# Turning y by DMA instead of on TensorE, with a new order of the maxima and inverses and two PSUM buffers for o

### What is the reference?

```
def reference(x, cond, weights, w1, w2):      # x 128x32x256, weights 200x32x32, w1 1024x256, w2 256x1024, f32
    y = einsum('bct,bcd->bdt', x, weights[cond])
    h = gelu(bitlinear(y, w1))                # tanh form
    return x + bitlinear(h, w2)

def bitlinear(x, w):                          # exact value of the straight-through form
    xs = 127 / clip(max|x| over the row, 1e-5);  ws = 1 / clip(mean|w|, 1e-5)
    xq = clip(round(x * xs), -128, 127) / xs;    wq = clip(round(w * ws), -1, 1) / ws
    return xq @ wq.T
```

### What was edited?

From pair 3 on, ACT writes the rounded y as int16 into SBUF (`y_int`), SP issues a transposing DMA into `y_turned`, and DVE copies that to `y_t`. PE no longer turns those pairs. The PSUM bank `yt_ps`, which is then free, becomes the second buffer for o; tiles alternate between the two. In the DVE steps that hold a pair's maximum, the inverses of y and g go ahead of the output scales. In SP's program each turning comes ahead of the store of an earlier pair. The wait on `y_int_ready` stands twice in `turn_pair`, and `turn_issued` is incremented and not waited for.

```diff
@@ -56,6 +57,7 @@
     HALF = 512
     DIRECT = 6
     RING = 4
+    TURNED = 3
     WARM_UP = 4, 9, 2, 2
 
     x_rows = x.rearrange("b c t -> (b c) t").rearrange("(n p) t -> p n t", p=P)
@@ -114,6 +116,8 @@
         y_inv = sb("y_inv", [P, 2 * 2], F32)
         h_scale = sb("h_scale", [P, 2 * 2], F32)
         y_mag = sb("y_mag", [P, 2, 2 * D], F32)
+        y_int = sb("y_int", [P, 2, 2 * D], I16)
+        y_turned = sb("y_turned", [P, 2, 2 * D], I16)
         y_t = sb("y_t", [P, 2, 2 * D], BF16)
         g = sb("g", [P, RING, H], F32)
         g_mag = sb("g_mag", [P, RING, H], F32)
@@ -165,6 +169,9 @@
         h_scale_ready = sem("h_scale_ready")
         y_mag_ready = sem("y_mag_ready")
         yt_ps_ready = sem("yt_ps_ready")
+        y_int_ready = sem("y_int_ready")
+        y_turned_in = sem("y_turned_in")
+        turn_issued = sem("turn_issued")
         y_t_ready = sem("y_t_ready")
         h_ready = sem("h_ready")
         g_ready = sem("g_ready")
@@ -175,7 +182,7 @@
         y_max_done, y_step_done = sem("y_max_done"), sem("y_step_done")
         g_max_done, g_step_done, o_scale_done = sem("g_max_done"), sem("g_step_done"), sem("o_scale_done")
         o_ready = sem("o_ready")
-        result_ready = sem("result_ready")
+        o_free = sem("o_free")
         last_rounded, last_turned = sem("last_rounded"), sem("last_turned")
         stored = sem("stored")
 
@@ -191,6 +198,7 @@
             return rows, diag[:, 2 * part:2 * part + 2, C * j:C * j + C]
 
 
+        o_of = [o_ps, yt_ps[:, :].bitcast(F32)]
         last_sums = [y_ps, h_ps[0][:, 0:HALF], h_ps[0][:, HALF:H], h_ps[1][:, 0:HALF]]
 
         def w1_bank(n):
@@ -233,8 +241,16 @@
                     diag = mix[1][C * j:C * j + C, :].rearrange("c (k p) -> c k p", k=QUAD)
                     sp.dma_start(diag[:, DIRECT - QUAD:QUAD, C * j:C * j + C], rows).then_inc(mix_in[1], 16)
 
+            def turn_pair(pair, n):
+
+                sp.wait_ge(y_int_ready, pair + 1 - TURNED)
+                sp.wait_ge(y_int_ready, pair + 1 - TURNED)
+                sp.sem_inc(turn_issued, 1)
+                sp.dma_start_transpose(y_turned[:, n, :].rearrange("p (c q) -> p c q", q=P),
+                                       y_int[:, n, :]).then_inc(y_turned_in, 16)
+
             def store(pair):
-                sp.wait_ge(result_ready, 2 * pair + 2)
+                sp.wait_ge(o_free, 2 * pair + 2 + len(o_of))
                 sp.dma_start(out_rows[:, bass.ds(2 * pair, 2), :],
                              x_tiles[:, bass.ds(2 * pair, 2), :]).then_inc(stored, 16)
 
@@ -266,20 +282,27 @@
             sp.wait_ge(x_in, 48)
             load_x(3 * QUAD, QUAD).then_inc(x_in, 16)
             sp.wait_ge(y_ready, 4)
+            turn_pair(3, 1)
             load_mix(3, 1)
             with sp.Fori(1, QUADS // 2 - 1) as i:
                 for parity in range(2):
                     quad = 2 * i + parity
+                    turn_pair(2 * quad, 0)
                     store(2 * quad - 4)
                     sp.wait_ge(x_in, 16 * quad + 32)
                     load_x(QUAD * (quad + 2), QUAD).then_inc(x_in, 16)
+                    turn_pair(2 * quad + 1, 1)
                     store(2 * quad - 3)
                     sp.wait_ge(y_ready, 2 * quad + 2)
                     load_mix(quad + 2, parity)
-            with sp.Fori(2 * (QUADS - 4), TILES // 2 - 1) as pair:
+            for quad in range(QUADS - 2, QUADS):
+                for n in range(2):
+                    turn_pair(2 * quad + n, n)
+                    store(2 * quad - 4 + n)
+            for pair in range(TILES // 2 - 4, TILES // 2 - 1):
                 store(pair)
             for tile in (TILES - 2, TILES - 1):
-                sp.wait_ge(result_ready, tile + 1)
+                sp.wait_ge(o_free, tile + 1 + len(o_of))
                 sp.dma_start(out_rows[:, tile:tile + 1, :], x_tiles[:, tile:tile + 1, :]).then_inc(stored, 16)
             sp.wait_ge(stored, 16 * (TILES // 2 + 1))
 
@@ -348,7 +371,7 @@
             def turn_pair(pair, n):
 
                 pe.wait_ge(y_mag_ready, pair + 1)
-                if not isinstance(pair, int) or pair >= 1:
+                if pair >= 1:
                     pe.wait_ge(y_t_ready, pair)
                 for e in range(2):
                     for c in range(DK):
@@ -373,7 +396,9 @@
                         pe.wait_ge(mix_in[1], 16 * SPT)
                 else:
                     pe.wait_ge(mix_in[parity], 8 * SPT * (quad + parity))
-                if not isinstance(pair, int) or pair >= 1:
+                if not isinstance(pair, int) or pair > TURNED:
+                    pe.wait_ge(y_int_ready, pair - TURNED)
+                elif pair >= 1:
                     pe.wait_ge(y_mag_ready, pair)
                 diag = mix[parity]
                 for e in range(2):
@@ -402,7 +427,11 @@
                 else:
                     pe.wait_ge(g_mag_ready, s + 1)
                 if isinstance(s, int) and s == TILES - 2:
+                    turned = o_ps[:, :].bitcast(F16)
+                    pe.wait_ge(o_free, TILES - 5 + len(o_of))
+                elif isinstance(s, int) and s == 1:
                     turned = yt_ps
+                    pe.wait_ge(y_t_ready, TURNED)
                 else:
                     turned = gt_ps
                     if isinstance(s, int) and s == TILES - 1:
@@ -420,27 +449,22 @@
                     pe.wait_ge(last_turned, 1)
                 else:
                     pe.wait_ge(g_t_ready, s + 1)
-                sums = o_ps
+                sums = o_of[k % 2]
                 if isinstance(s, int) and s >= TILES - len(last_sums):
                     sums = last_sums[s - TILES]
-                elif not isinstance(s, int) or s >= 1:
-                    pe.wait_ge(result_ready, s)
+                else:
+                    pe.wait_ge(o_free, s + 1)
                 for c in range(HK):
                     ins = nc.tensor.matmul(sums[:, 0:D], g_t[:, k, c * P:(c + 1) * P], w2_t[:, c, :],
                                            start=(c == 0), stop=(c == HK - 1))
                 ins.then_inc(o_ready, 1)
-
-            def stage1(quad, parity, n):
-
-                turn_pair(2 * quad + n - 1, (n - 1) % 2)
-                mix_pair(quad, parity, n)
 
             def step(i, k, stage1_n=None, parity=0):
                 s = QUAD * i + k
                 up(s, k, 2 * i + k // 2)
                 down(s - 4, k)
                 if stage1_n is not None:
-                    stage1(i + 1, parity, stage1_n)
+                    mix_pair(i + 1, parity, stage1_n)
                 turn(s - 2, (k - 2) % RING)
 
             def total(at, part, start, stop):
@@ -514,7 +538,6 @@
                     for k in range(QUAD):
                         step(2 * i + 1 + parity, k, k // 2 if k % 2 == 0 else None, parity)
 
-            turn_pair(2 * QUADS - 1, 1)
             for k in range(QUAD):
                 step(QUADS - 1, k)
 
@@ -557,9 +580,13 @@
 
             def copy_pair(pair, n):
 
-                dve.wait_ge(yt_ps_ready, pair + 1)
-                nc.vector.tensor_scalar(y_t[:, n, :], yt_ps[:, 0:2 * D], -HALF_OFFSET, None,
-                                        ALU.add).then_inc(y_t_ready, 1)
+                if isinstance(pair, int) and pair < TURNED:
+                    dve.wait_ge(yt_ps_ready, pair + 1)
+                    nc.vector.tensor_scalar(y_t[:, n, :], yt_ps[:, 0:2 * D], -HALF_OFFSET, None,
+                                            ALU.add).then_inc(y_t_ready, 1)
+                else:
+                    dve.wait_ge(y_turned_in, 16 * (pair + 1 - TURNED))
+                    nc.vector.tensor_copy(y_t[:, n, :], y_turned[:, n, :]).then_inc(y_t_ready, 1)
 
             def tile_max(s, k):
                 dve.wait_ge(g_ready, s + 1)
@@ -592,10 +619,10 @@
 
                 dve.wait_ge(o_ready, s + 1)
                 dve.wait_ge(o_scale_done, s + 1)
-                sums = last_sums[s - TILES] if isinstance(s, int) and s >= TILES - len(last_sums) else o_ps
+                sums = last_sums[s - TILES] if isinstance(s, int) and s >= TILES - len(last_sums) else o_of[k % 2]
                 row = x_all[:, bass.ds(s * D, D)]
                 nc.vector.scalar_tensor_tensor(row, sums[:, 0:D], o_scale_of(s, k), row,
-                                               ALU.mult, ALU.add).then_inc(result_ready, 1)
+                                               ALU.mult, ALU.add).then_inc(o_free, 1)
 
             def weight_mean(total, mean):
 
@@ -637,15 +664,16 @@
                 tile_max(s, k)
                 copy_pair(pair - 1, 1 - n)
                 pair_max(pair, n)
+                pair_step(pair, n)
                 tile_step(s, k)
-                pair_step(pair, n)
+                pair_inv(pair, n)
+                tile_inv(s, k)
+                pair_h_scale(1 - n)
                 tile_o_scale(s, k)
-                pair_inv(pair, n)
-                pair_h_scale(1 - n)
-                tile_inv(s, k)
 
```

(14 more changed lines are left out.)

### Where does the old version spend its time?

One profiled execution on the slowest core, in us unless ns is written; L12 is line 12 of the kernel. 1 busy time (PEld: TensorE's weight loads), 2 busy tenths in 40 slices (PEclk: granted clock), 3 DMA queues, 4 the chain that ended last, 5 costly groups with the idle time before them and its releaser, 6 DMA issues.

```text
span 110.1 us, 2782 instructions
## 1 busy us (share of the span) xinstructions
PE 99.1 (90%) x825; PEld 71.8 (65%) x825; DVE 94.4 (86%) x270; ACT 83.1 (75%) x112; POOL 45.9 (42%) x56
## 2 busy tenths in 40 slices
PE   5995495957999999999999999999999997999980
PEld 1444254635777777777777777777777776677760
DVE  5268879999798989898989898989898989998880
ACT  4027977597697969796979697969796979799800
POOL 6577608344444444444444444444444444444300
PEclk9999999999999999999999999999999999999999
DMA  0998487167008040814080407140202020302035
GB/s 13 327 294 252 113 304 222 23 207 213 8 0 263 32 119 0 237 48 117 5 256 30 119 0 243 42 119 0 95 0 95 0 95 0 101 16 82 0 97 194
DMA packets 14660, 12.06 MB, mean 110 GB/s; under 512 B 4596, under 2 KB 13908, under 8 KB 14652
## 3 DMA queue, kind: packets, MB, share of 16 engines
q1 hardware_dynamic: 14172, 11.34, 33.6%
q0 software_dynamic: 336, 0.62, 2.0%
q10 hardware_dynamic: 144, 0.00, 0.1%
HBM read 7.34 MB, written 4.62 MB: 109 GB/s over the span
## 4 chain that ended last, share of the span: by engine, by line
PE 72%; DVE 8%; ACT 7%; issue 5%; DMA 3%; POOL 1%; ACTq 0%
PE h_ps L392 21%; PE o_ps L429 21%; PE gt_ps L413 12%; PE y_ps L381 12%; PE yt_ps L355 3%; DMA mix_rows<-in_cond_w,row_of 3%; ACT y_mag L755 2%; ACT g L764 2%; DVE y_max L542 2%; ACT w_t L790 2%; PE h_ps L452 2%; PE h_ps L429 2%; DVE g_max L566 1%; ACT g_t L771 1%; POOL mix_rows L311 1%
## 5 line engine op out<-in xcount | busy, mean ns | idle before, releaser
L333 POOL TENSOR_SCALAR g_mag<-g,g_inv 128x1024 f32<-128x1024 f32 x31 | 34.7, 1119 | 48.8 <-DVE g_inv L584 48.8
L566 DVE TENSOR_REDUCE g_max<-g 128x1 f32<-128x1024 f32 x32 | 38.8, 1212 | 2.5 <-ACT g L764 2.4
L771 ACT ACTIVATE g_t<-gt_ps 128x1024 bf16<-128x1024 f16 x30 | 30.9, 1029 | 10.6 <-PE gt_ps L413 10.6
L764 ACT ACTIVATE g<-h_ps,h_scale 128x1024 f32<-128x1024 f32 x32 | 35.9, 1121 | 1.0 <-PE h_ps L392 1.0
L392 PE MATMUL h_ps<-w_t,y_t 128*128 128x512 bf16 x128 | 32.9, 379 | 0.6 <-ACT w_t L790 0.6
L429 PE MATMUL o_ps<-w_t,g_t 128*128 128x256 bf16 x224 | 29.0, 273 | 0.0
L429 PEld LDWEIGHTS o_ps<-w_t,g_t 128*128 128x128 bf16 x224 | 21.9, 98 | 8.5
L413 PE MATMUL gt_ps<-ident,g_mag 128*128 128x128 f16 x248 | 18.9, 219 | 2.2 <-ACT g_t L771 2.1
L413 PEld LDWEIGHTS gt_ps<-ident,g_mag 128*128 128x128 f16 x248 | 16.3, 98 | 4.9 <-issue 2.2
L381 PE MATMUL y_ps<-x_all,mix 128*128 (+1 forms) x64 | 17.3, 393 | 1.1 <-ACT mix L785 1.1
L392 PEld LDWEIGHTS h_ps<-w_t,y_t 128*128 128x128 bf16 x128 | 11.2, 98 | 8.6 <-ACT w_t L790 0.8
(11 more groups left out here) (71 smaller groups left out, 62.0 us busy)
## 6 DMA issues: line engine op xcount, KB each, us to landing
out<-x_all SPq DMA_DIRECT2D x15, 256.0 KB, 2.2
x_all<-in_x SPq DMA_DIRECT2D x7, 512.0 KB, 4.0
w_in<-in_w SPq DMA_DIRECT2D x2, 512.0 KB, 4.4
w_in<-in_w SPq DMA_DIRECT2D x4, 256.0 KB, 3.3
x_all<-in_x SPq DMA_DIRECT2D x2, 256.0 KB, 4.9
mix_dram<-mix_samples SPq DMA_DIRECT2D x1, 384.0 KB, 2.9
mix<-mix_dram SPq DMA_DIRECT2D x24, 16.0 KB, 1.7
out<-x_all SPq DMA_DIRECT2D x2, 128.0 KB, 1.9
```

Source lines behind the costliest of these rows:

```text
L333: nc.gpsimd.tensor_scalar(g_mag[:, k, :], g[:, k, :], g_inv[:, k:k + 1], MAGIC, ALU.mult, ALU.add).then_inc(g_mag_ready, 1)
L566: nc.vector.tensor_reduce(g_max[:, k:k + 1], g[:, k, :], AX.X, ALU.max, apply_absolute_value=True).then_inc(g_max_done, 1)
L764: nc.scalar.activation(g[:, k, :], h_ps[k % 2][:, :], ACT.Gelu_apprx_tanh, scale=h_scale[:, k:k + 1]).then_inc(g_ready, 1)
L771: nc.scalar.activation(g_t[:, k, :], turned[:, :], ACT.Copy, bias=-HALF_OFFSET).then_inc(g_t_ready, 1)
```

### What were the times without the change?

| what | value |
|---|---|
| median of 3 runs | 111.72 us (111.61 to 112.97) |
| profiled execution, its own time | 111.83 us |
| profiled execution, span | 110.1 us |
| PE busy | 99.1 us, 90% of the span, 825 matmuls |
| DVE busy | 94.4 us, 86% |
| ACT busy | 83.1 us, 75% |
| POOL busy | 45.9 us, 42% |
| granted TensorE clock over the span | 0.999 |
| DMA | 12.06 MB, mean 110 GB/s |

### What happened to the run time?

New time over old: 0.9714, so faster.

The changed kernel takes 108.66 us, median of 4 runs (108.56 to 109.44). The kernel before, run beside it, took 112.34 us, median of 4 (111.61 to 114.77). The ratio is 0.9714, with a 95% interval of 0.9662 to 0.9766: 2.9% faster. It compares fast runs only and leaves out the slow one of 114.77 us, so it lies nearer to 1 than the quotient of the two medians. The profiled executions have spans of 110.1 and 106.9 us, so the traces differ by 3.2 us.

The account below looks back on a forecast made before the run. PE, without idle time mid-kernel at 5.51 us per pair, was taken as the bound. Removed transposes 2.9 us plus a stall of 0.66, less 0.8 lost to DMA latency: 111.7 - 2.7 = 109.0 us, between 107.6 and 114.5.

Parts of the forecast that it names:

- 0.22 us for the four transposes: Middle of the kernel: the change takes a pair's four transposes, 0.22 us, off PE; 2.9 us over thirteen pairs.
- DVE close behind PE: Middle of the kernel: PE bounds it, with DVE close behind and only short waits such as 0.18 us.
- 2.6 to 3.3 us with its hop: Turning by DMA: assumed latency of the 128 KB transposing transfer, including the hop to the queue.
- a room of 3.0 us: From the rounding's end to DVE's copy of that pair: about 3.0 us for issue, transpose and landing.
- 0.8 us of the gain to be lost: Pairs turned by DMA: latency holds DVE in some pairs, costing 0.8 us of the 3.5 us gain.
- 0.15 us of room by an earlier inverse: DVE's small operations: inverses come 0.15 us sooner, an estimate, counted in the DMA's room.
- The copy from SBUF: DVE's int16 copy of turned y: should cost no more than the 0.41 us of the PSUM copy.
- the 0.66 us at the end: Ahead of the last pair's transposes: PE's stall of 0.66 us goes, as nothing on PE awaits that rounding.
- the last pair's 0.22: Last of the thirteen pairs: its transposes leave PE, 0.22 us counted as on the chain.
- The second buffer for o: PSUM buffers for o: the second removes no wait that PE shows and only lets DVE lag; no gain credited.
- The way to the other side: Loop from maximum to copy: a 3.9 us transpose makes the period 6.15 us, about 119 us; slower by over 2%: 0.24.

### Why was the prediction right in sign and size, and which of its terms were not?

**The main cause: PE work that left a stretch in which PE hardly idles.** The kernel became 2.9% faster (108.66 us, a ratio of 0.9714). In the steady part PE's work sets the period of a pair of tiles: 5.51 us before, 5.23 to 5.28 after, save one period of 5.48. Of the 3.2 us between the traces, 2.70 lie in eleven such periods. With the DMA, the second o buffer and the new order kept and only four 128x128 transposes per pair put back on PE (of the identity, their results unused), the eleven periods took 60.60 us again, as before the change, against 57.90 after it. That shows the cause for the steady part.

**The size per pair.** The forecast took 0.22 us for the four transposes. The period shrank by 0.23 to 0.28. The rest is the mixing behind them: its piece of the chain was 0.92 us before and is 0.87 to 0.89 now that it follows o directly. With the transposes put back, its four f32 matmuls took 1.08 us in the timeline again; without them 1.03 or 1.05, and 1.08 and 1.13 in the two longest periods, 5.28 and 5.48.

**DVE is now close to its limit as well.** The forecast saw DVE close behind PE. From 50 to 70 us it is busy 19.34 of 20.00 us after the change, 18.30 before, and its waits for o and for gelu are gone. In the two longest periods it stood about 0.46 us ahead of a result, with no cause that the profile shows. The delay went on to the maximum and the rounding of y, and by the program PE mixes the next pair only once that rounding has read y's bank. In the period of 5.48 us:

```profile
71.03 0.48 DVE L624 SCALAR_TENSOR_TENSOR x_all<-o_ps,o_scale,x_all 128x256 f32 x1 [0.45 <-issue]
...
74.88 1.13 PE L406 MATMUL y_ps<-x_all,mix 128*128 x4
```

The rounding ended at 74.72, and PE loaded the weights of the mixing at 74.87, after 0.26 us without a load. So taking still more work off PE should win little as long as DVE keeps its own; that is an inference from these busy times and waits, and no run tested it.

**The latency of the DMA.** The forecast put the transposing transfer at 2.6 to 3.3 us with its hop and a room of 3.0 us; it was to fit just so, and 0.8 us of the gain to be lost. Landing and hop took 2.6 us in the median (2.5 and 0.1), the lower end, in a room of 3.1 us (67.1 - 64.0), so about 0.5 us is to spare. What bears this out is the kernel with a second transposing DMA ahead of the needed one: it added 1.25 us and only 0.8 of it showed in the period. The forecast's 0.15 us of room by an earlier inverse did not come that way. y's inverse starts 0.92 us after the start of its maximum before and after the change, and also with the old order of DVE's small operations put back, a kernel that took 108.67 us. Before (the maximum began at 63.31):

```profile
64.23 0.17 DVE L552 RECIPROCAL y_inv<-y_step 128x2 f32<-128x2 f32 x1
```

The rounding came about 0.17 us sooner behind the maximum for another reason: before, ACT was busy with a gelu right up to the rounding at 64.60; after, its gelu was done at 62.60 and it stood 0.57 us until the inverse was there. The copy from SBUF takes 0.28 us against 0.41 from PSUM, so that step held. The sum of 109.0 us came close to the measured 108.66 partly by luck. It was 2.9 + 0.66 - 0.8 = 2.7 us of gain. In the traces the eleven steady periods gave 2.70, with nothing like 0.8 lost, the start gave 0.51 that was not forecast, and the end nothing of what was credited there.

**The step that failed: the 0.66 us at the end, and the last pair's 0.22.** The forecast credited PE's wait ahead of the last pair's transposes, and those transposes, as a pure gain. The end of the kernel gained nothing: 20.11 us before, 20.12 after, from the last steady h on. DVE, in order, now stands at the copy of the last pair until the DMA has landed, and g of the next tile, its maximum and its rounding stand behind it. The timeline of the changed kernel:

```profile
91.51 0.61 PE L442 MATMUL gt_ps<-ident,g_mag 128*128 128x128 f16 x8 [0.65 <-ACT g_t L807]
...
93.01 0.29 DVE L589 CAST y_t<-y_turned 128x512 bf16<-128x512 int16 x1 [1.23 <-DMA y_turned<-y_int]
...
93.74 1.21 DVE L593 TENSOR_REDUCE g_max<-g 128x1 f32<-128x1024 f32 x1
...
96.61 0.62 PE L442 MATMUL gt_ps<-ident,g_mag 128*128 128x128 f16 x8 [0.57 <-POOL g_mag L356]
```

In the steady part DVE's program has the result and the maximum of the next tile ahead of each copy; in the end part the last copy is the first thing, so DVE was at it at 93.01 - 1.23 = 91.78 us, 3.5 us after the copy before, and the DMA had been issued only at 90.55. With this copy moved behind the maximum of the next tile, the end took 19.6 us in the trace, 0.5 less; the time of that kernel (108.72 us, 108.00 to 109.29) is too scattered to show it. The other wait, 0.65 us ahead of the turning of g at 91.51, is there with and without that move: PE now comes sooner to this turning and waits for ACT's copy of the turned g before it, instead of for the rounding of y. Crediting a removed wait in full, without asking what stood next, was the fault.

**The second buffer for o was misjudged.** The forecast said that it removes no wait that PE shows and only lets DVE lag. The first is true of the trace before, and says nothing of the kernel after, in which DVE has less slack and a DMA in its path. With one buffer the changed kernel took 110.06 us, 1.4 more. Most periods were the same. Of the 1.87 us that eleven periods took more, 1.6 lie in two of them, where DVE was late and PE waited for the result to leave the only buffer: 0.44 us in the first steady period, with no late DMA, and 0.68 us after a DMA that landed late and held DVE for 0.93 us at the copy.

**What the forecast left out: the start.** g of tile 1 is now turned into the freed bank, and PE no longer waits 2.06 us for ACT's copy of tile 0. Only 0.51 us of it reached the steady part, and with that one edit undone the steady part began 0.31 us later; steady parts of kernels with the same start began up to 0.4 us sooner than this one, and in one execution 0.8 us later, so these sizes are rough. Other waits stood behind the one that went. PE's timeline of the kernel before, and two rows of the changed kernel:

```profile
25.53 0.61 PE L413 MATMUL gt_ps<-ident,g_mag 128*128 128x128 f16 x8 [2.06 <-ACT g_t L771]
```

```profile
22.87 1.10 PE L406 MATMUL y_ps<-x_all,mix 128*128 128x256 f32 x4 [0.98 <-issue]
...
27.47 1.13 PE L406 MATMUL y_ps<-x_all,mix 128*128 x4 [0.86 <-DMA mix<-mix_dram]
```

**The way to the other side was real.** The forecast's counter-case was a loop from y's maximum over rounding, DMA and copy to the next maximum, which would set the period once it is longer than PE's work: 6.15 us at a DMA of 3.9 us. With a second transposing DMA ahead of the needed one, which brings its landing to about 3.8 us, the period settled at 6.04 to 6.09 us and the kernel took 120.37 us. A DMA that lands 1.25 us later turns this change from 2.9% faster into 7% slower.

**Left open.** Why single transfers land late (up to 4.2 us beside a median of 2.5), and how much of the spread between executions that makes. Part of the spread goes with the granted clock: the 20 runs of the kernel before that stood beside the further kernels took 111.38 to 112.37 us at a mean clock of 0.997 or more (11 runs), 112.81 to 113.36 at 0.985 (5), and 113.49 to 114.21 at 0.966 to 0.981 (4). The kernel with the PE work put back scattered from 110.16 to 113.47 us even at a clock of 0.999 or 1.000, so its total shows the level only roughly; the periods in its trace all took 5.50 to 5.52 us.

### What carries over to other kernels?

Where an engine has no idle time for many periods, count what the change takes off that engine per period, and then check the loops through the engine that gets the new wait: the time from an in-order engine's first operation of the loop, around through the DMA and back to it, must stay under the new period, with room for a late landing. Look how much idle time the next engine has left, as it bounds what a further change of the same kind can win. Judge a second buffer by the schedule after the change, not by the waits of the one before. Credit no wait at the start or the end before looking at what stands behind it.

### What did the runs show of the hardware?

A transposing DMA of 128 x 512 int16 from SBUF to SBUF (128 KB) occupies SP's queue for 1.20 us in the median, against about 0.40 us for a plain store in the steady part, and lands 2.5 us after its issue in the median; plain stores of 128 and 256 KB from SBUF landed in 1.9 and 2.2 us. In the runs here the longest landing of the 13 in an execution was between 2.9 and 4.2 us. The Trainium skill, page "Advanced Engine Details and Errata", section "X-Bar Transpose (TRN2)", says that such DMAs are as fast as regular ones; at this size the trace differs: the landing is 0.6 us longer than that of the plain 128 KB store, and the measurement decides. No run here shows their rate in a long transfer.

The 13 transfers added 7,071 packets and 1.69 MB to the page's DMA counts, which is 544 packets for each.
